# Late row maxima chained through tensor_tensor_reduce, and the pair addition moved behind four maxima

**Trace summary.** One profiled execution on the slowest core, in us unless ns is written; L12 is line 12 of the kernel. 1 busy time (PEld: TensorE's weight loads), 2 busy tenths in 40 slices (PEclk: granted clock), 3 DMA queues, 4 the chain that ended last, 5 costly groups with the idle time before them and its releaser, 6 DMA issues.

```text
span 1143.8 us, 27720 instructions
## 1 busy us (share of the span) xinstructions
PE 1092.8 (96%) x10784; PEld 762.2 (67%) x10784; DVE 879.0 (77%) x2229; ACT 600.0 (52%) x1100; POOL 527.9 (46%) x330
## 2 busy tenths in 40 slices
PE   7999999999899999999999999999999997888797
PEld 5788788888565556556656555565688886775454
DVE  6756766676588888888888888886588886668677
ACT  4222223222566666666666666677444435456675
POOL 1000000010478888887788887876466550000234
PEclk9999999999899999999999999999999999998999
DMA  8878896769745566665555566622499886652867
GB/s 290 302 261 280 307 351 231 246 235 295 193 99 119 117 135 149 149 148 112 117 120 118 130 148 149 149 78 75 156 329 301 288 292 201 199 167 58 271 193 251
DMA packets 167616, 223.35 MB, mean 195 GB/s; under 512 B 10688, under 2 KB 95168, under 8 KB 167488
## 3 DMA queue, kind: packets, MB, share of 16 engines
q1 hardware_dynamic: 167488, 221.62, 66.3%
HBM read 143.69 MB, written 77.63 MB: 193 GB/s over the span
## 4 chain that ended last, share of the span: by engine, by line
PE 80%; DVE 9%; DMA 4%; issue 4%; ACT 1%; SPq 1%; DVEq 0%; POOL 0%; ACTq 0%
PE p_bank L1729 12%; PE p_bank L1749 11%; PE p_bank L1768 10%; PE p_bank L1812 7%; PE p_bank L1813 7%; PE p_bank L1814 7%; PE p_bank L868 4%; PE p_bank L1788 4%; DVE tried L1499 3%; PE p_bank L390 2%; PE p_bank L353 2%; PE p_bank L351 2%; PE p_bank L844 2%; PE p_bank L352 2%; PE p_bank L880 2%
## 5 line engine op out<-in xcount | busy, mean ns | idle before, releaser
L1638 ACT ACTIVATE p_t<-p_bank 128x512 f32<-128x512 f32 (+1 forms) x608 | 305.8, 586 | 131.5 <-PE p_bank L1749 129.6
L1499 DVE CUSTOM_DVE_ANT_0 tried<-p_bank,ban 128x512 bf16<-128x512 f32 (+3 forms) x512 | 228.2, 485 | 70.4 <-PE p_bank L1729 70.3
L1729 PE MATMUL p_bank<-k_stack,q_stack 96*128 96x512 f32 (+3 forms) x768 | 235.8, 367 | 1.3 <-ACT p_t L1638 0.9
L1749 PE MATMUL p_bank<-q_stack,k_stack 97*128 97x512 f32 (+3 forms) x768 | 218.0, 355 | 7.1 <-DVE mx_e L1499 4.6
L1385 POOL TENSOR_TENSOR p_sum<-p_sum,p_t 128x2048 f32<-128x2048 f32 x45 | 207.0, 4600 | 3.8 <-ACT p_t L1638 3.8
L1729 PEld LDWEIGHTS p_bank<-k_stack,q_stack 96*128 96x128 f32 x768 | 136.6, 190 | 75.4 <-issue 33.5
L1502 DVE TENSOR_REDUCE mx_ab<-p_bank 128x1 f32<-128x512 f32 x256 | 163.7, 683 | 0.0
L1749 PEld LDWEIGHTS p_bank<-q_stack,k_stack 97*128 97x128 f32 x768 | 132.7, 191 | 37.7 <-DVE mx_e L1499 13.3
L1768 PE MATMUL p_bank<-p_t,v_tile 128*32 128x512 f32 (+3 forms) x1536 | 156.2, 493 | 0.9 <-POOL p_t L1366 0.9
L1370 POOL TENSOR_SCALAR_AFFINE_SELECT p_t<-p_t 128x512 f32<-128x512 f32 x112 | 71.7, 641 | 74.3 <-ACT p_t L1638 74.3
L1353 POOL MEMSET k_stack<- 1x4096 f32 x1 | 3.5, 3517 | 219.8 <-DVE c_lo L1567 219.8
(11 more groups left out here) (139 smaller groups left out, 2084.9 us busy)
## 6 DMA issues: line engine op xcount, KB each, us to landing
q_stack<-q_hi SPq DMA_DIRECT2D x64, 256.0 KB, 6.3
k_stack<-k_hi SPq DMA_DIRECT2D x30, 512.0 KB, 9.8
x_in<-in_x SPq DMA_DIRECT2D x8, 1024.0 KB, 9.7
x_t<-in_x_t SPq DMA_DIRECT2D x8, 1024.0 KB, 9.0
k_hi<-k_hi_s SPq DMA_DIRECT2D x8, 1024.0 KB, 5.5
k_lo<-k_lo_s SPq DMA_DIRECT2D x8, 1024.0 KB, 7.5
v_rows<-v_out SPq DMA_DIRECT2D x8, 1024.0 KB, 7.8
q_hi<-q_hi_s SPq DMA_DIRECT2D x8, 1024.0 KB, 4.2
```

Source lines behind the costliest of these rows:

```text
L1499: dve.tensor_tensor_reduce(scrap, got, ban0[:] if i == 0 else ban[:, CH - w:CH], 1.0, -3e38, ALU.add, ALU.max, to[:, col:col + 1]).then_in ...
L1638: act.activation(pt[:, k % SLOTS_P, u * m:(u + 1) * m, 0:w], bank[:, RINGS["score", n][0], 0:m * w].rearrange("p (m w) -> p m w", m=m), AC ...
L1729: pe.matmul(bank[:, to, 0:w], qs[it % SLOTS][0:R, i * P // CH, h, i * P % CH:i * P % CH + P], ks[it % SLOTS][0:R, h, t0:t0 + w], start=Tru ...
L1749: mm = pe.matmul(bank[:, to, h % m * w:(h % m + 1) * w], ks[slot][0:R + 1, h, j * P:(j + 1) * P], qs[slot][0:R + 1, sh, h, CH - w:CH], sta ...
```

**Timings so far.**

| what | value |
|---|---|
| time, median of 3 runs | 1139.82 us (1137.43 to 1141.36) |
| profiled execution: time / span | 1145.62 us / 1143.8 us |
| attention stretch, 281 to 799 us: TensorE / VectorE / ScalarE busy | 518 us: 509.08 / 425.10 / 346.32 us |
| granted TensorE clock in that stretch, share of full speed | 0.99 |
| TensorE's waits in the trace from 230 to 800 us: on VectorE's maxima (L1499) | 4.6 us, 14 times, longest 0.3 us |
| VectorE's pair addition waiting for GpSimd's mask, whole trace | 2.1 us, once |

**Reference program.**

```
def _L0_xattn_ref(q, k, v, Wq, Wk, Wv, bv, Wo, bo):      # B=4, S=1024, 16 heads of 32
    qh, kh, vh = projections of q, k, v, by heads
    scores = jnp.einsum('bhsd,bhtd->bhst', qh, kh) * scale
    mask = jnp.triu(jnp.ones((Sq, Sq), dtype=bool), k=0).at[0, 0].set(False)
    scores = jnp.where(mask, -jnp.inf, scores)
    probs = jax.nn.softmax(scores, axis=-1)
    out = jnp.einsum('bhst,bhtd->bhsd', probs, vh)
    return out.transpose(0, 2, 1, 3).reshape(Bq, Sq, HIDDEN_F) @ Wo.T + bo

x = x + _L0_xattn_ref(_layernorm(x), ctx_1024, ctx_1024, ...)
x = x + _L0_ffn_ref(_layernorm(x), ...)          # routed experts, not touched here
```

**Change tried.** Each of the 16 late row maxima has two products. The first of the two goes into mx_a as before (by tensor_reduce, or by tensor_tensor_reduce with the mask). The second is always a tensor_tensor_reduce that begins from the first one's value (a 128x1 operand in place of the constant -3e38) and writes mx_l; eight of the sixteen seconds in an iteration are unmasked and 512 wide, and add a stretch of zeros where they were tensor_reduce. The last tensor_reduce and its semaphore go; the late turn waits for the count of maxima. pair_up moves from ahead of the eight maxima of group 1 to behind the fourth of them.

```diff
@@ -962,6 +962,12 @@
     assert len(set(FIRST)) == HG * ST // 2 and len(set(LATE)) == HG * ST
     NC = len(CHUNKS)
     TRIED = [sum(c[3] for c in CHUNKS[:n] if c[4]) for n in range(NC + 1)]
+    AFTER = {}
+    for n in range(EARLY, NC):
+        for other in range(EARLY, n):
+            if CHUNKS[other][:2] == CHUNKS[n][:2]:
+                AFTER[n] = other
+    FIRST_AFTER = min(AFTER)
 
     GROUPS = [[k, k + 1] for k in range(0, NS, 2)]
     SLOTS_P = 4
@@ -976,7 +982,7 @@
 
     INVERSIONS = {1: 1, 3: 0}
     PAIR = (2, 3)
-    PAIR_AT = 1
+    PAIR_AT, PAIR_SLOT = 1, 4
     TURN_SLOT = 2
 
     SHARE = [[2, 1, 3, 0, 0, 0, 0, 0], [1, 2, 1, 1, 1, 0, 0, 2], [2, 1, 1, 0, 1, 1, 0, 2], [2, 0, 1, 0, 1, 1, 2, 0],
@@ -1020,12 +1026,12 @@
         v_tile0 = sb("v_tile0", [P, ST, P], F32)
         tried0 = sb("tried0", [P, 4, CH], BF16)
         q_stack0 = sb("q_stack0", [P, 2, HG, CH], F32R)
-        ban = sb("ban", [P, CH], F32)
+        ban = sb("ban", [P, CH + P], F32)
         ban0 = sb("ban0", [P, P], F32)
         ident = sb("ident2", [P, P], F32)
         ones = sb("ones", [P, HD], F32)
         mx_e = sb("mx_e", [P, HG * ST // 2], F32)
-        mx_ab = sb("mx_ab", [P, 2, HG * ST // 2], F32)
+        mx_a = sb("mx_a", [P, HG * ST // 2], F32)
         mx_l = sb("mx_l", [P, HG * ST // 2], F32)
         m_row = [sb(f"m_row{i}", [HG * ST // 2, P], F32R) for i in range(2)]
         pt_at = nc.sbuf_base
@@ -1143,7 +1149,6 @@
         values_done = sem("values_done")
         mx_filled = sem("mx_filled")
         mx_read = sem("mx_read")
-        mx_ready = sem("mx_ready")
         mx_turned = sem("mx_turned")
         m_row_ready = sem("m_row_ready")
         m_placed = sem("m_placed")
@@ -1266,7 +1271,7 @@
                 sp.dma_start(w_raw[:, 0], wr[0]).then_inc(w_in[0], 16)
                 sp.dma_start(x_t[:], xt[0]).then_inc(x_t_loaded, 16)
                 moments_out(0)
-                sp.dma_start(ban[:, CH - P:CH], a.mask_st[0]).then_inc(const_in, 16)
+                sp.dma_start(ban[:, CH:CH + P], a.mask_st[0]).then_inc(const_in, 16)
                 sp.dma_start(ban0[:], a.mask_st[1]).then_inc(const_in, 16)
                 sp.dma_start(ident[:], a.ident).then_inc(const_in, 16)
 
@@ -1487,27 +1492,29 @@
                     if c == 0 and it > 0:
                         dve.wait_ge(mx_turned, 2 * it - 1)
                     if c == EARLY and it > 0:
-                        dve.wait_ge(mx_ready, it)
+                        dve.wait_ge(mx_read, it * NC)
+                    if c == FIRST_AFTER and it > 0:
+                        dve.wait_ge(mx_turned, 2 * it)
                     dve.wait_ge(mx_filled, n + 1)
-                    to = mx_e if c < EARLY else mx_ab[:, int(t0 > 0)]
+                    to = mx_e if c < EARLY else mx_l if c in AFTER else mx_a
                     col = h * (ST // 2) + i % (ST // 2)
                     got = bank[:, RINGS["chunk", n][0], 0:w]
-                    if diag:
+                    if diag or c in AFTER:
                         scrap = tried0[:, n % 4, 0:w]
+                        so_far = -3e38
                         if n >= 4:
                             dve.wait_ge(mx_read, n - 3)
-                        dve.tensor_tensor_reduce(scrap, got, ban0[:] if i == 0 else ban[:, CH - w:CH],
-                                                 1.0, -3e38, ALU.add, ALU.max, to[:, col:col + 1]).then_inc(mx_read, 1)
+                        if c in AFTER:
+                            so_far = mx_a[:, col:col + 1]
+                            dve.wait_ge(mx_read, n - c + AFTER[c] + 1)
+                        spared = ban0[:] if i == 0 else ban[:, CH + P - w:CH + P] if diag else ban[:, 0:w]
+                        dve.tensor_tensor_reduce(scrap, got, spared, 1.0, so_far, ALU.add, ALU.max,
+                                                 to[:, col:col + 1]).then_inc(mx_read, 1)
                     else:
                         dve.tensor_reduce(to[:, col:col + 1], got, AX.X, ALU.max).then_inc(mx_read, 1)
-                    if c == NC - 1:
-                        dve.wait_ge(mx_read, n + 1)
-                        if it > 0:
-                            dve.wait_ge(mx_turned, 2 * it)
-                        dve.tensor_reduce(mx_l[:], mx_ab[:].rearrange("p t c -> p c t"), AX.X, ALU.max).then_inc(mx_ready, 1)
 
                 dve.memset(ones[:], 1.0).then_inc(const_ready, 1)
-                dve.memset(ban[:, 0:CH - P], 0.0).then_inc(const_ready, 1)
+                dve.memset(ban[:, 0:CH], 0.0).then_inc(const_ready, 1)
                 for k in range(KD):
                     dve.wait_ge(piece_hi, 2 * k + 1)
                     dve.tensor_tensor(c_lo[:, k], c_in[:, k], c_hi[:, k].bitcast(F32),
@@ -1589,9 +1596,9 @@
                             half = INVERSIONS[g]
                             if it - half >= 0:
                                 invert(it - half, half)
-                        if g == PAIR_AT and it < NIT - 1:
-                            pair_up(it)
-                        for n in range(BEFORE[it, g], BEFORE[it, g] + TAKES[it][g]):
+                        for at, n in enumerate(range(BEFORE[it, g], BEFORE[it, g] + TAKES[it][g])):
+                            if g == PAIR_AT and at == PAIR_SLOT:
+                                pair_up(it)
                             maximum(n)
                 invert(NIT - 1, 1)
                 router.vector(dve)
@@ -1732,7 +1739,7 @@
                 def turn(t):
                     it, late = t // 2, t % 2
                     if late:
-                        pe.wait_ge(mx_ready, it + 1)
+                        pe.wait_ge(mx_read, (it + 1) * NC)
                     else:
                         pe.wait_ge(mx_read, it * NC + EARLY)
                     to = reuse("turn", t)
```

**Forecast.** The prediction took TensorE as nearly always busy in attention, stalling once an iteration for VectorE. Gains of 1.5 us over the iterations and about 0.7 us in the first made 2.2 us less: 1137.6 us, range 1133.0 to 1142.0 us.

**Effect.** The kernel now needs 1.4% more time.

The changed kernel takes 1154.06 us (median of 6 runs, 1149.44 to 1158.25) against 1138.86 us for the kernel before on the same chip (6 runs, 1134.58 to 1141.36): a ratio of 1.0135, 95% interval 1.0105 to 1.0164. It is slower by about 15 us; the forecast was 2.2 us faster.

A forecast was written before the change was run, and what follows sets the result against it.

The forecast's parts named there:

- A score waits 0.33 us an iteration for the first maximum of group 1: Attention, group 1: with pair_up behind four maxima, the first ends about 1.1 us earlier; 15 iterations gain 5.0 us at most.
- The stall moves to the products behind the addition: Group 1: the last score can come only 0.16 us earlier; 0.10 us an iteration gained, 1.5 us in all.
- About 0.7 us are won in the first iteration: First iteration: pair_up stood waiting for a mask with the maxima behind it; about 0.7 us gained.
- The last tensor_reduce is off the path: Late maxima: it costs 188 ns sixteen times, 3.0 us, but VectorE then idles 0.81 us for the next chunk; no gain.
- A change of operation from tensor_reduce to tensor_tensor_reduce costs nothing: Unmasked maxima that change operation: 685 ns instead of 683, nothing on the path.
- The way to the other side: Groups 2 to 5: 16 chained maxima, some 60 ns longer each; TensorE could feel 0.4 us; about 1144 us; slower: chance 0.12.

**Why the kernel became slower, and where the prediction failed.**

The prediction was wrong in its direction. It had TensorE win 0.10 us in each attention iteration; a typical iteration (the median of 15, from late turn to late turn) went from 32.57 to 33.41 us.

Some words for what follows: an iteration has six groups of work, numbered from 0. In each, TensorE makes chunks (products whose row maxima VectorE takes) and scores, and both take six PSUM banks in turn. So a product waits until the one six places before it has been read. A group closes with its value products and sums. The late turn is a product that comes once in an iteration; times within one are counted from it.

**The main cause is the place of the pair addition on VectorE.** In the kernel before, the addition of two steps' exponentials (1.18 us) ran between a softmax inversion and the eight row maxima of group 1. Behind four of those maxima it does two kinds of harm. First, the product of the group's first maximum isn't there yet when the inversion ends: VectorE now idles 0.42 us there, in a gap that the addition used to fill. Second, the addition stands in front of the fifth maximum, whose PSUM bank TensorE wants next: TensorE waits 0.74 us an iteration, 11.2 us over 15 of them, where it waited 0.33 us on the first maximum before. With the move alone, and the maxima as they were, an iteration took 33.11 us and the kernel 1.0075 times the time before (1.0052 to 1.0097). With the addition behind six maxima instead of four, and nothing else changed, both waits were gone, an iteration took 31.99 us and the kernel took 0.993 times the time before (0.9908 to 0.9952).

These rows of the kernel before show what the addition covered. The inversion's last transpose and the first maximum are on VectorE; the late turn and the group's first product are on TensorE:

```profile
529.75 0.71 DVE L1470 STREAM_TRANSPOSE r_sb<-r_t 128x512 f32<-128x512 f32 x1
...
531.49 0.55 DVE L1499 CUSTOM_DVE_ANT_0 tried<-p_bank,ban 128x384 bf16<-128x384 f32 x1
```

```profile
526.31 0.27 PE L1739 MATMUL p_bank<-ident,mx_l 128*16 128x128 f32 x1
...
530.40 0.44 PE L1729 MATMUL p_bank<-k_stack,q_stack 96*128 96x384 f32 x1
```

**The second cause is the start value of the chained maxima,** which begin from the value of an earlier maximum. A maximum that begins from a 128x1 tile takes 747 ns at 512 wide, one that begins from a constant 686 ns. The same operations from a constant, with the last reduction kept, left the iteration at 32.57 us; the chain with the addition in its old place made it 32.85 us and the kernel 1.0047 times the time before (1.0023 to 1.0071). It is felt in group 4, where chained maxima follow one another without a gap and five 512-wide products wait for their banks: from the first product to the score behind the five it took 1.31 us in the changed kernel and 1.10 us before, in a typical iteration. Of the 256 times 61 ns, 15.6 us in all, TensorE felt 4.4 us in the fourteen iterations behind the first (460.1 us with the chain alone, 455.7 us before).

The two add up: 1.0047 times 1.0075 is 1.0122, within the interval of the whole change (1.0105 to 1.0164), and per iteration 0.28 and 0.54 us make 0.82 us of the 0.84 us.

| kernel | typical iteration, us | first iteration, us | the fourteen behind it, us | ratio (95%) |
|---|---|---|---|---|
| before | 32.57 | 37.99 | 455.7 | 1 |
| chain and move (the change) | 33.41 | 36.51 | 467.7 | 1.0135 (1.0105 to 1.0164) |
| chain alone | 32.85 | 38.41 | 460.1 | 1.0047 (1.0023 to 1.0071) |
| move behind four alone | 33.11 | 36.25 | 463.3 | 1.0075 (1.0052 to 1.0097) |
| tensor_tensor_reduce from a constant | 32.57 | 38.00 | 456.0 | 1.0022 (1.0006 to 1.0038) |
| move behind six alone | 31.99 | 38.12 | 447.7 | 0.993 (0.9908 to 0.9952) |

Point by point:

- *A score waits 0.33 us an iteration for the first maximum of group 1, and the move removes that wait.* Right: the score starts without a wait, about 0.5 us earlier in the iteration (5.30 us after the late turn instead of 5.80). But the first maximum itself came only 0.6 us earlier (it starts 4.56 us after the late turn instead of 5.18), where the prediction had 1.1 us: the gap took the rest.
- *The stall moves to the products behind the addition, because VectorE's work up to the sixth maximum is the same sum, and 0.10 us an iteration are left as a gain.* This is the step that failed. The stall did move, but the sum was not the same: the read-out of the sixth maximum ends 8.15 us after the late turn instead of 7.59, so 0.56 us later. The prediction took it that the first maximum begins as soon as the inversion ends. VectorE's row of the kernel before showed no idle time there only because the addition covered it; TensorE's rows had that first product start at 530.40 us, just as the addition began. Most of the 0.56 us is the 0.42 us of idle time; the addition also got 0.04 us longer (1186 to 1222 ns). The value products of the group start 0.56 us later in the iteration as well. The step also checked the last score against the sixth maximum alone, and left out the chunk ahead of it, which takes the bank of the fifth and stands still for 0.74 us. The last score waits too, as forecast: its weight load stands idle 0.18 us for the sixth maximum.
- *About 0.7 us are won in the first iteration, where the addition waited for a mask.* The first iteration did become shorter, from 37.99 to 36.51 us, and with the move alone to 36.25 us, but the runs speak against the reason. Behind six maxima the addition has no wait for the mask either, and the first iteration took 38.12 us. What the gain goes with is TensorE's granted clock. All six traces show TensorE wait 2.0 us for a transfer there. Behind that wait the granted clock was 0.51 from 300 to 306 us in the kernel before (its 1.2 GHz level), and 0.50 to 0.53 over 6 us with the chain alone, with the constant and behind six maxima. With the addition behind four maxima, with or without the chain, it stayed at 1.00 (2.4 GHz). A 512-wide score took 0.43 us from its start to the next product's before, and 0.23 us in the changed kernel. Whether the move kept the clock up or chance did is open, with one trace of each kernel; either way the term came out as a gain by luck.
- *The last tensor_reduce is off the path.* Nothing in the runs speaks against it: VectorE still idles 0.74 us ahead of the first maximum of the next iteration. No run took that reduction away by itself.
- *A change of operation from tensor_reduce to tensor_tensor_reduce costs nothing.* Right by the rows: 686 against 684 ns and an unchanged iteration.
- *The way to the other side: a start value of some 60 ns each, 0.4 us an iteration.* It came true in kind: 61 ns, and 0.28 us an iteration. A slower kernel was given a chance of 0.12; this was only the smaller of the two causes.

These are the rows of that score and the product behind it in the first iteration, before and then in the changed kernel:

```profile
302.15 0.63 PE L1749 MATMUL p_bank<-q_stack,k_stack 97*128 97x512 f32 x1
302.58 0.41 PE L1729 MATMUL p_bank<-k_stack,q_stack 96*128 96x256 f32 x1
```

```profile
299.20 0.39 PE L1756 MATMUL p_bank<-q_stack,k_stack 97*128 97x512 f32 x1
299.43 0.31 PE L1736 MATMUL p_bank<-k_stack,q_stack 96*128 96x256 f32 x1
```

TensorE's repeated wait is of a kind that the Trainium skill describes in "Perfetto Trace Analysis", section "Optimization Strategy": the same gap repeating on the engine that should be saturated can mean that there is no room for the next tile. The trace agrees, with a wait of 0.74 us on a PSUM bank once in each of 15 iterations. Here the cure needed no more room: with the banks as they were, another order on VectorE took the wait away.

What stays open: the fourteen iterations behind the first explain 12.0 us (467.7 less 455.7), and the ratio stands for 12.0 to 18.7 us of 1138.86. The first iteration gave 1.5 us back in the one trace of the changed kernel, in an execution with a mean granted clock of 0.993; four of its six runs had 0.987 to 0.989, and no trace shows what their first iteration took. In the traces the time outside of the 15 iterations goes from 644.7 us (behind six) to 650.7 us (chain alone) without an order that the changes would explain.

**What to carry to other kernels.**

The part of an instruction that runs while its engine would wait anyway costs nothing. Moved out of that gap, the instruction takes its full time from the engine and leaves the gap behind, and what that costs depends on what stands behind it in its new place. Before moving one, look up when the input of the next instruction in line is ready, on the engine that makes it, since an engine's row shows no idle time where the moved instruction covered it. Then follow the new place through the buffers: every product that reuses one released after the moved instruction has to be checked, and not the last of the group alone. Here the addition behind four maxima cost 0.75%, and behind six it was a gain of 0.7%.

**What the runs showed of the hardware.**

A start value read from a 128x1 tile lengthened VectorE's tensor_tensor_reduce by a nearly fixed amount, at each of the four widths: 66 ns at 128 columns (282 to 348), 58 ns at 256 (421 to 479) and at 384 (555 to 613), 61 ns at 512 (686 to 747). With it the next maximum starts 0.67 us after a 512-wide one, where it starts 0.61 us after one from a constant.
